# Router logits by held gate columns and two transposes, with other small moves in the opening of a conditioned mixture-of-experts kernel

**Trace summary.** The page is one execution under the profiler, slowest core; times in us unless marked ns, Lnnn a source line. Parts: engine busy times, 40 slices in busy tenths (PEclk is TensorE's granted clock), DMA queues, the critical chain, the costliest instruction groups (busy, mean ns, idle before and its releaser), DMA issues.

```text
span 106.2 us, 2134 instructions
## 1 busy us (share of the span) xinstructions
PE 97.2 (92%) x738; PEld 88.2 (83%) x738; DVE 56.1 (53%) x142; ACT 53.7 (51%) x97; POOL 60.5 (57%) x82
## 2 busy tenths in 40 slices
PE   5999999999978689999999999999999999999900
PEld 1537987888848679999999999999999999999900
DVE  0036567599840767898866585751512333302290
ACT  4035155792458458566584848475665774320000
POOL 7998000000577778778777877877777773370000
PEclk9999999999999999999999999999999999999997
DMA  3899999992052212101112111312322111001932
GB/s 84 296 415 420 432 414 429 417 383 71 3 51 62 68 26 57 50 25 53 50 31 63 37 50 25 53 33 45 60 52 70 49 49 53 25 31 42 358 119 99
DMA packets 4428, 13.67 MB, mean 129 GB/s; under 512 B 1057, under 2 KB 1186, under 8 KB 3650
## 3 DMA queue, kind: packets, MB, share of 16 engines
q1 hardware_dynamic: 2514, 9.86, 23.8%
q0 software_dynamic: 1472, 3.06, 12.5%
q10 hardware_dynamic: 432, 0.61, 1.6%
HBM read 10.96 MB, written 2.57 MB: 128 GB/s over the span
## 4 chain that ended last, share of the span: by engine, by line
PE 77%; DMA 9%; DVE 4%; issue 3%; ACT 2%; POOL 1%; POOLq 0%; DVEq 0%; ACTq 0%
PE py L806 18%; PE gu L788 12%; PE gu L777 8%; PE gu L779 7%; PE gu L778 7%; DMA xg<-table,src_idx 4%; PE gu L693 3%; PE px L681 3%; DMA late<-y_rows 3%; PE gu L696 3%; PE gu L698 3%; DVE base L638 3%; PE gu L653 3%; PE px L758 2%; DMA y_rows<-late,dst_idx 2%
## 5 line engine op out<-in xcount | busy, mean ns | idle before, releaser
L314 POOL DMA_INDIRECT xg<-table,src_idx x23 | 26.1, 1134 | 23.8 <-DVE src_idx L557 17.1
L322 POOL DMA_INDIRECT y_rows<-late,dst_idx x23 | 25.3, 1101 | 9.9 <-issue 5.2
L598 DVE TENSOR_TENSOR h<-silu,gu 128x512 f32<-128x512 f32 x23 | 15.6, 686 | 23.0 <-PE gu L788 14.4
L806 PE MATMUL py<-w_raw,h 128*128 x184 | 23.1, 276 | 0.0
L806 PEld LDWEIGHTS py<-w_raw,h 128*128 128x128 f32 x184 | 21.8, 192 | 0.2 <-issue 0.2
L777 PE MATMUL gu<-xh,w_hi 128*128 128x256 f32 x64 | 18.7, 293 | 0.5 <-issue 0.4
L779 PE MATMUL gu<-xh,w_lo 128*128 128x256 f32 x64 | 18.1, 283 | 0.0
L778 PE MATMUL gu<-xl,w_hi 128*128 128x256 f32 x64 | 18.1, 282 | 0.0
L390 ACT ACTIVATE silu<-gu 128x512 f32<-128x512 f32 x23 | 13.7, 595 | 7.6 <-PE gu L788 4.4
L788 PE MATMUL gu<-xs,wide 128*128 128x128 f32 x112 | 13.9, 278 | 1.2 <-ACT xs L386 1.2
L397 ACT ACTIVATE late<-py,slot_gate 128x128 f32<-128x128 f32 x23 | 8.5, 368 | 12.6 <-PE py L806 11.1
(11 more groups left out here) (134 smaller groups left out, 122.1 us busy)
## 6 DMA issues: line engine op xcount, KB each, us to landing
w_raw<-in_w SPq DMA_DIRECT2D x6, 1024.0 KB, 12.0
table<-xr SPq DMA_DIRECT2D x2, 264.0 KB
wide<-in_x_cols SPq DMA_DIRECT2D x1, 512.0 KB, 4.0
ws_raw<-in_ws SPq DMA_DIRECT2D x1, 512.0 KB, 5.0
base<-in_x_rows SPq DMA_DIRECT2D x1, 512.0 KB, 13.8
late<-y_rows SPq DMA_DIRECT2D x2, 256.0 KB, 3.6
late<-y_rows ACTq DMA_DIRECT2D x2, 256.0 KB, 3.8
out<-base SPq DMA_DIRECT2D x2, 256.0 KB, 2.1
```

Source lines behind the costliest of these rows:

```text
L314: nc.gpsimd.indirect_dma_start(out=xg[:, u], out_offset=None, in_=table, in_offset=bass.IndirectOffsetOnAxis(ap=src_idx[:, u:u + 1], axis= ...
L322: nc.gpsimd.indirect_dma_start(out=y_rows, out_offset=bass.IndirectOffsetOnAxis(ap=dst_idx[:, u:u + 1], axis=0), in_=yb[:, u], in_offset=None,
L598: tt(h[:, i % 2, F * half:F * half + F], silu[:, n % 2], gu[:, 2 + n % 2], ALU.mult).then_inc(mix_done, 1)
L806: ins = mm(py[:, m % 2, 0:D], h[:, i % 2, stride * c + P * k:stride * c + P * k + P], w2_raw[:, bass.ds(e, 1), P * c:P * c + P].rearrange( ...
```

**Old kernel.**

| | before |
|---|---|
| median of 3 runs (lowest, highest) | 107.84 us (107.72, 108.17) |
| profiled execution: its time, its span | 107.99 us, 106.2 us |
| TensorE matmul busy | 97.2 us (92%) |
| VectorE, ScalarE, GpSimd busy | 56.1, 53.7, 60.5 us |
| share of TensorE in the chain that ended last | 77% |
| TensorE busy between 7 and 26 us, between 26 and 31 us, between 40 and 90 us | 18.94 of 19, 4.71 of 5, 49.91 of 50 us |
| TensorE's longest wait after 5 us: for the first gather | 0.6 us |
| granted clock of TensorE, every stretch up to 90 us | 1.00 |
| traffic of the 16 DMA engines from 4 to 22 us, 22 to 26 us, 26 to 31 us | 392 to 431, 219, 19 GB/s |

**Computes.**

```python
w_down = down_project * (cond @ down_gamma) + cond @ down_beta
w_up = up_project * (cond @ up_gamma) + cond @ up_beta
x2 = relu(x @ w_down) @ w_up + x
logits = x2 @ gate_W.T
top_v, top_i = top_k(softmax(logits), 2)
routed = sum over the two chosen experts e of top_v * ((silu(x2 @ w1_e) * (x2 @ w3_e)) @ w2_e)
shared = mean over the 8 shared experts of (silu(x2 @ w1_s) * (x2 @ w3_s)) @ w2_s
out = x + 0.5 * shared + 0.5 * routed
```

**Change tried.** The gate weights come in four equal copies side by side (32 columns). Instead of 8 products that hold 128 tokens each and stream the 8 gate columns, the 32 gate columns are held in one quarter of the array for each 128 tokens, and the tokens are streamed, four quarters beside each other, once for each batch (`score`). ScalarE copies each result to `turned`, and one 128 by 128 transpose for each batch brings the tokens back onto the partitions (`turn_scores`). `logits` is read with a stride of 32 from then on. The high parts of shared phase 0 stand between the two transposes. The eight row turns (`turn_rows`) move ahead of `places`. `ws_hi` and `ws_lo` are made in halves, the first low half ahead of the adapter's last addition. GpSimd gathers 128 rows once into a tile that nobody reads, ahead of the first real gather. The warm-up tile shrinks from 512 to 128 columns, the first product of the conditions takes 128 columns instead of 64, and a few more warm-up products of 128 columns are added. ScalarE splits the second tile's rows between the two Silus of step 0's phase, instead of after it. The core of the diff:

```diff
     PHASES = SHARED + 2 * BIG + SMALL
-    assert D == P and S == F == 512 and SHARED == 8 and E == 8 and AT_GATE + E == params.shape[1]
+    assert D == P and S == F == 512 and SHARED == 8 and E == 8 and AT_GATE + H == params.shape[1]
...
         zeros = sb("zeros", [1, W])
-        warm = sb("warm", [P, 512], BF16)
+        warm = sb("warm", [P, P], BF16)
         before = sb("before", [P, P], BF16)
...
+        turned = sb("turned", [P, TG])
+        row_of = sb("row_of", [P, 1], U32)
+        first_rows = sb("first_rows", [P, D])
         top = sb("top", [P, TOPK, TT])
...
         step_done = sem("step_done")
+        scored, scores_copied = sem("scored"), sem("scores_copied")
         logits_done, below_done, exps_done, sel_done, places_done = (
...
         y_done, y_out, gate_ready = sem("y_done"), sem("y_out"), sem("gate_ready")
-        scattered = sem("scattered")
+        scattered, first_gathered = sem("scattered"), sem("first_gathered")
         chosen_in = [[sem(f"chosen_in{k}{b}") for b in range(B)] for k in range(TOPK)]
...
                 (expert_iota[:], [[1, E]], 0, 0),
+                (row_of[:], [[1, 1]], 0, 1),
             ):
...
                                allow_small_or_imprecise_dtypes=True).then_inc(consts_step, 1)
-            pool.wait_ge(consts_step, 22)
+            pool.wait_ge(consts_step, 23)
             for g in range(G):
...
                                channel_multiplier=0, allow_small_or_imprecise_dtypes=True).then_inc(consts_step, 1)
-            pool.wait_ge(consts_step, 30)
+            pool.wait_ge(consts_step, 31)
             nc.gpsimd.memset(zeros[:], 0.0).then_inc(consts, 1)
...
+            nc.gpsimd.indirect_dma_start(
+                out=first_rows[:], out_offset=None, in_=x_rows,
+                in_offset=bass.IndirectOffsetOnAxis(ap=row_of[:], axis=0)).then_inc(first_gathered, 16)
+            pool.wait_ge(first_gathered, 16)
             pool.wait_ge(stored, 16 * (B + 1))
...
             act.wait_ge(ws13_in, 16)
-            activation(ws_hi, ws13_raw[:], ACT.Copy).then_inc(ws_hi_done, 1)
-            for b in range(B):
+            for part in range(2):
+                cols = slice(F * part, F * part + F)
+                activation(ws_hi[:, cols], ws13_raw[:, cols], ACT.Copy).then_inc(ws_hi_done, 1)
+
+            def x2_hi(b):
                 act.wait_ge(x2_done, b + 1)
                 activation(x2h[:, S * b:S * b + S], x2T[:, S * b:S * b + S], ACT.Copy).then_inc(x2h_done, 1)
+
+            def copy_scores(b):
+                act.wait_ge(scored, b + 1)
+                activation(turned[:, P * b:P * b + P], (px[:, 1, 0:P], py[:, 0, 0:P])[b], ACT.Copy).then_inc(scores_copied, 1)
+
+            x2_hi(0)
+            copy_scores(0)
+            copy_scores(1)
+            x2_hi(1)
             act.wait_ge(below_done, 1)
...
                     silu_g(n)
+                    if i == 0:
+                        split_x(1)
                     if n == phases(i)[0] and i + 2 < TILES:
                         weights(i + 2)
-                if i + 1 < TILES:
+                if 1 < i + 1 < TILES:
                     split_x(i + 1)
...
             tt(w_up[:], w_up[:], px[:, 1, D:2 * D], ALU.add).then_inc(up_ready, 1)
+
+            def shared_lo(part):
+                cols = slice(F * part, F * part + F)
+                dve.wait_ge(ws_hi_done, part + 1)
+                tt(ws_lo[:, cols], ws13_raw[:, cols], ws_hi[:, cols].bitcast(F32), ALU.subtract).then_inc(ws_lo_done, 1)
+
+            shared_lo(0)
             dve.wait_ge(x_in, 16)
...
                    xT[:, S * b:S * b + S].rearrange("p (g s) -> p g s", g=2), ALU.add).then_inc(x2_done, 1)
-            dve.wait_ge(ws_hi_done, 1)
-            tt(ws_lo, ws13_raw[:], ws_hi.bitcast(F32), ALU.subtract).then_inc(ws_lo_done, 1)
+            shared_lo(1)
...
             dve.wait_ge(consts, 1)
-            logits = px[:, 0, 0:TT * E].rearrange("p (j e) -> p j e", e=E)
+            logits = px[:, 0, 0:TT * H].rearrange("p (j r) -> p j r", r=H)[:, :, 0:E]
+            ranks = px[:, 0, 0:TT * E].rearrange("p (j e) -> p j e", e=E)
             counts = px[:, 0, TT * E:TT * E + E]
...
             after(did(reduce(sums[:], parts[:], AX, ALU.add)))
-            did(tt(over[:], logits, wide_j(sums[:, 2]), ALU.is_ge))
+            did(tt(over[:], ranks, wide_j(sums[:, 2]), ALU.is_ge))
             did(ts(shift[:], sums[:, 1], -1.0, float(UNITS * P - P), ALU.mult, ALU.add))
-            ranked = did(stt(rank[:], logits, -MIDDLE, wide_j(sums[:, 0]), ALU.add, ALU.add))
+            ranked = did(stt(rank[:], ranks, -MIDDLE, wide_j(sums[:, 0]), ALU.add, ALU.add))
             after(ranked - 1)
...
                 for _ in range(times):
-                    mm(bank[:, 0:P], warm[:, 0:P], warm[:, 0:P], start=True, stop=True)
+                    mm(bank[:, 0:P], warm[:], warm[:], start=True, stop=True)
...
             for _ in range(WARM):
-                mm(gu[:, 0], warm[:, 0:P], warm[:], start=True, stop=True)
+                mm(gu[:, 0].rearrange("p (a b) -> p a b", b=P), warm[:], warm[:].unsqueeze(1).to_broadcast([P, 4, P]),
+                   start=True, stop=True)
+            busy(3, gu[:, 0])
...
             for b in range(B):
-                i = mm(gu[:, 2 + b, 0:2 * H], md[:, AT_COND + P * b:AT_COND + P * b + P], md[:, 0:2 * H],
-                       start=True, stop=True)
+                i = mm(gu[:, 2 + b, 0:P], md[:, AT_COND + P * b:AT_COND + P * b + P], md[:, 0:P], start=True, stop=True)
             i.then_inc(mods_done, 1)
...
             i.then_inc(inner_done, 1)
-            busy(4, gu[:, 3])
+            busy(6, gu[:, 3])
             pe.wait_ge(up_ready, 1)
...
             pe.wait_ge(params_in, 16)
-            for j in range(TT):
-                if j == TB:
-                    busy(4, gu[:, 3])
-                pe.wait_ge(x2_done, j // TB + 1)
-                i = mm(px[:, 0, E * j:E * j + E], x2T[:, P * j:P * j + P], pr[:, AT_GATE:AT_GATE + E],
-                       start=True, stop=True)
-            i.then_inc(logits_done, 1)
+
+            def score(b):
+                pe.wait_ge(x2_done, b + 1)
+                for g in range(G):
+                    j = TB * b + g
+                    i = mm((px[:, 1], py[:, 0])[b][H * g:H * g + H, 0:P], pr[:, AT_GATE:AT_GATE + H], x2T[:, P * j:P * j + P],
+                           start=True, stop=True)
+                i.then_inc(scored, 1)
+
+            def turn_scores(b):
+                pe.wait_ge(scores_copied, b + 1)
+                i = nc.tensor.transpose(px[:, 0, P * b:P * b + P], turned[:, P * b:P * b + P], ident[:])
+                if b == B - 1:
+                    i.then_inc(logits_done, 1)
...
                         mm(acc, ws_hi[:, cols], x2h[:, tokens], start=True, stop=False)
-                    if "lo" in which:
-                        pe.wait_ge(ws_lo_done, 1)
+                    if "w_lo" in which:
+                        pe.wait_ge(ws_lo_done, part + 1)
                         mm(acc, ws_lo[:, cols], x2h[:, tokens], start=False, stop=False)
+                    if "x_lo" in which:
                         pe.wait_ge(x2l_done, b + 1)
...
                     pe.wait_ge(second_mixed, n - 1 - FC)
-                shared1_part(n, ("hi", "lo"))
+                shared1_part(n, ("hi", "w_lo", "x_lo"))
...
-            for which in ("hi", "lo"):
-                for n in range(2):
-                    shared1_part(n, (which,))
+            score(0)
+            busy(4, gu[:, 3])
+            score(1)
+            pe.wait_ge(consts, 1)
+            turn_scores(0)
+            shared1_part(0, ("hi",))
+            turn_scores(1)
+            shared1_part(1, ("hi",))
+            for n in range(2):
+                shared1_part(n, ("w_lo",))
+            for n in range(2):
+                shared1_part(n, ("x_lo",))
+            turn_rows(0)
+            turn_rows(1)
             pe.wait_ge(sel_done, 1)
-            pe.wait_ge(consts, 1)
             places = px[:, 0, 0:TT * E].rearrange("p (j e) -> p j e", e=E)
...
             i.then_inc(places_done, 1)
-            turn_rows(0)
-            turn_rows(1)
             shared1(2)
...
             pe.wait_ge(rows_done, B)
-            busy(6, py[:, 0])
+            busy(8, py[:, 0])
             turn_x(0)
...
         "mods": mods,
-        "params": np.concatenate([down, np.concatenate([up] * (128 // up.shape[0])), gate], axis=1),
+        "params": np.concatenate([down, np.concatenate([up] * (128 // up.shape[0]))] + [gate] * (up.shape[0] // E), axis=1),
         "w13": np.concatenate([w1, w3], axis=2).transpose(1, 0, 2),
...
```

**Outcome.** Run time went up by 1.4%.

| | before | after |
|---|---|---|
| median (lowest, highest), 6 runs each | 107.59 us (107.28, 108.17) | 109.03 us (108.77, 109.57) |
| ratio, 95% interval | | 1.0138 (1.0098 to 1.0177) |
| profiled execution: its time, its span | 107.99, 106.2 us | 108.88, 107.0 us |
| mean granted clock of TensorE over the span | 0.993 | 0.957 |

The changed kernel is slower by 1.4%, 1.44 us. The forecast was 105.7 us. In the table and in all that follows, ratios and their intervals leave out executions more than 1.5% above the fastest one of the same kernel, and medians, lowest and highest are of all.

What follows compares the result with a forecast made beforehand. TensorE is busy 49.91 of 50 us from 40 to 90 us, so the routed tiles' start sets the time. List 0.7 plus gather 0.6 us give 106.5; an earlier pace gives 105.0; weighed evenly 105.7 us, range 104.3 to 107.2.

Steps and rivals of the forecast that it cites:

- The routed part keeps its length, so the time moves with its start: Routed tiles: TensorE is busy 49.91 of 50 us from 40 to 90 us, so time moves as much as their start.
- The logits and the choice come earlier: Routing's opening: logits at 12.8 us instead of 13.73, choice at 16.0 instead of 16.89; this alone gives nothing.
- The list ends 0.7 us earlier at the old pace, and the pace may rise some 3 us sooner: Routing: without row turns delaying TensorE the list ends 0.7 us earlier; the denser opening's earlier pace could bring 105.0 us.
- The first gather's 0.83 us of issue mostly vanishes after a gather made beforehand: Between list and first gather: a gather made beforehand removes most of 0.83 us of issue, a gain of 0.6 us.
- More is hardly to be had, for the bulk loads hold the table's store until about 24 us: Ahead of the first gather: bulk loads hold the table's store until about 24 us, so hardly less than 105.0 us.
- the careful case of the forecast: Whole kernel without an earlier pace: 0.7 us from the list and 0.6 from the gather, together 1.3 us, giving 106.5 us.
- The way to the slower side: a late rise of the pace, 109 us: Opening: narrow, interrupted score work delays the pace past 19 us, shared phases run at 0.43 us each; 109 us, slower 0.09.

**Why the prediction was wrong.**

**The main cause.** The work on the routing was made 3.7 us shorter (list at 22.99 us instead of 26.66), but the first gather also needs the table in HBM, and the table's store, issued at 16.8 us, landed at 26.8 us. The gather started at 27.56 us against 27.55 before, so nothing of the gain arrived. With 2.25 MB of loads issued behind that store instead of ahead of it, and nothing else changed, the store landed at 21.6 us, the gather started at 24.09 us, and the changed kernel took 104.17 us instead of 109.04 in the same rounds. That is the shown cause of the missing gain. The loss beyond zero comes from the wait itself: TensorE stood for 2.73 us, its granted clock then fell to 0.50 (1.2 instead of 2.4 GHz), and the first 16 routed products took 2.98 us instead of 2.02. With 40 warm-up products put into the wait the gather still started at 27.52 us, the products took 2.02 us, and the kernel took 107.56 us, a ratio of 0.9921 to the kernel before.

**Step by step.**

- *The routed part keeps its length, so the time moves with its start.* The part behind the first tile held: from the first second-layer product to the start of the last scatter, 57.1 or 57.2 us in each of eight traces of both kernels and their variants. It failed for the first tile, whose clock the forecast took as given. From the first turn of gathered rows to the second layer it took 6.14 us before, 6.98 after and 5.68 with the wait filled. So the fall of the clock costs 1.3 us there, and the earlier split of the second tile's rows, which the forecast left out, gives 0.46 us back: TensorE's wait for those rows was 0.86 us before and 0.40 us with the wait filled.
- *The logits and the choice come earlier.* Right, and by more: the choice at 15.05 us, forecast 16.0.
- *The list ends 0.7 us earlier at the old pace, and the pace may rise some 3 us sooner.* Right in kind, too small in size. The pace rose at about 9 us instead of 19 (ten warm-up products of 128 columns took 0.78 us from 8.93 us, and 1.25 us from 8.83 in the kernel before), and the list came 3.7 us earlier. That the denser opening does it was not borne out: with the opening alone undone the pace rose at 10.2 us. Nor is the time of the rise a property of the program alone: the changed kernel rose at 9.1 us in one execution and at 3.7 us in another. What brings it forward was not isolated; in the two traces with the old scores, which stream 8 columns each, it rose at 17.3 and 19.4 us, and in the six with the new ones at 3.7 to 10.3 us. The Trainium skill's page "TensorE: Matmul & The Clock Gate", section "What's actually happening", says that the throttled state is the default and that activity releases it. The traces agree in that each of the eight rises came while TensorE was at work, and do not show which part of the work decides.
- *The first gather's 0.83 us of issue mostly vanishes after a gather made beforehand.* Wrong. The gap is 0.73 us behind the store and, with the 2.25 MB of loads behind the store, 0.73 us again behind the list, against 0.83 in both traces without that gather. So the gather made beforehand takes 0.10 us off the gap, not 0.6. From the start of the first gather to its landing it took 3.61 us instead of 3.73, 0.12 less, and GpSimd's own part of that was 0.95 us instead of 1.14.
- *More is hardly to be had, for the bulk loads hold the table's store until about 24 us.* **This is the step that failed.** It saw the right transfer and gave it the wrong time and the wrong weight. The load traffic does fall off at 24.5 us, but of the updates that the store's packets send, all but one had come by 26.1 us and the last came at 26.8 us, and the gather follows 0.73 us behind that. 24 us would have allowed a gather at about 24.7 and a gain of 2.8 us; 26.8 us allowed none. The trace of before held the warning: its store, issued at 20.8 us behind the same loads, landed at 26.4 us and its list came at 26.66 us, so with the store where it was, some 0.25 us could be gained and no more. Even the careful case of the forecast, 106.5 us, needed a gather at 26.3 us.
- *The way to the slower side: a late rise of the pace, 109 us.* The time is that of the result, the mechanism is not. The pace rose early. It was the work ending too early, with nothing behind it, that cost the clock.

**What the profile does not account for.** The two profiled executions differ by 0.9 us (107.99 and 108.88) and their spans by 0.8; the traces explain that: the first turn of gathered rows comes 0.11 us earlier, and from it to the second layer it takes 0.84 us more. The medians differ by 1.44 us. The changed kernel's waits differ from one execution to another (2.7 and 4.6 us in two traces of the same kernel, 2.98 and 3.20 us for the products), and so do the times at which the pace rises, so single executions spread; the remaining half microsecond was not traced to either.

**What to carry to other kernels.**

A path that ends in a transfer has two inputs, the instruction that is issued and the data it reads. Before shortening the computed one, look up when the other lands in the trace; here, in the kernel before, it landed 0.25 us ahead of the computed one, and 3.7 us of shortened work became a wait. The store, issued while large loads were in flight, finished behind them from either of the two queues that were tried, and 5 us earlier once 2.25 MB of them came after it: issue ahead of such a store only the loads that are needed before it. And if TensorE has to wait, either shorten the wait or fill it, since the wait is paid a second time at the slower clock behind it.

**What the runs showed of the hardware.**

- A store of 2 x 264 KB issued at 16.7 us, with loads in flight, landed at 26.26 us from ScalarE's queue; issued at 16.0 to 16.9 us from SyncE's, it landed at 26.3 to 26.8 us in four traces. The traffic had fallen to 71 GB/s and less by 24.5 us in the one that landed at 26.8: the last two microseconds were those of a few packets. With 2.25 MB of the loads behind it, it was issued at 17.0 us and landed at 21.6. The Trainium skill's page "DMA: Bandwidth & Descriptors", section "Queues, rings and completion order", states that the increment of the semaphore is a strongly ordered write that lands only after every earlier write from that DMA engine, across its queues. The landings fit that; no run here separates it from plain sharing of the engines.
- Waits of TensorE of 2.7 to 4.6 us ahead of the routed tiles were followed by a granted clock of 0.50 in all four traces that had one, and waits of 0.25 to 1.06 us by none in the four that had those. The 16 products behind them took 2.98 to 3.75 us instead of 2.02.
- The clock fell to 0.50 between 22 and 26 us as well, in the changed kernel and in the one with the wait filled, each time behind a wait of 0.6 to 0.7 us for the one-hot tensors and 16 products of 48 columns. Three other traces had the same wait and products and no such fall.
- In the opening the granted clock reads 1.00 while products of 512 columns are 0.43 us apart; between 23 and 25 us of the kernel after they are 0.43 us apart with 0.50 beside them. In all eight traces the record of the granted clock begins only with the first rise, at 3.7 to 19.4 us, and the column reads 1.00 ahead of it, so in an opening the distance of equal products has to be read, not that column.
